# Transfer sizes, buffers and bank choice changed through a two-layer transformer kernel on eight cores

### What is the reference?

```python
xn = layernorm(x)                                   # x: (8, 2048, 1024), one element on each core
s  = L0_attn_ref(xn, ...)                           # 16 heads, latent ranks 256 (k, v) and 512 (q), rope 32, causal
g  = silu(L0_ffn_ref(xn, ...))                      # two layers, below
out = x + s * g

def _layer(x, wqkv, qs, ksc, wo, lg, lb, w1, b1, w2, b2):
    h = shift_token(x)                              # right half of the columns comes from the token before
    q, k, v = split(h @ wqkv)                       # 8 heads of 64
    q, k = rotary_xpos(l2norm(q) * qs, l2norm(k) * ksc)
    x = x + local_attention(q, k, v) @ wo           # window 512, this block and the one before
    h = layernorm(shift_token(x)) * lg + lb
    a, g = split(h @ w1 + b1)                       # 2 x 2730
    return x + (a * gelu(g)) @ w2 + b2
```

### What does the change do?

- Weight transfers are issued in pieces of 1024 columns (1536 for the qkv weights) where one transfer took the whole. The front's last five weights wait for the fourth transpose of x.
- In the attention, residual tiles have six slots, three of them in new room. The shifted right half is loaded into the tile's own slot (before: two slots apart), so that one instruction normalises the tile. Normalising x to start the first layer goes from GpSimd to ScalarE.
- The sum of squares for q and k is taken in two groups of four. GpSimd's rope product is written into the output's place.
- The planner may place the attention's tiles in more banks, counts larger costs for the weight issues, charges an added delay between engines, puts attention blocks 40 ranks apart (before: 50), and ranks several steps otherwise. The order on all engines is computed anew.
- In the last stage tiles 0 to 7 have eight slots of their own in the room of the dead normed input `hA`, tiles 8 to 15 keep the four; x has four slots; silu, the addition and the store go by halves; the order becomes 0, 1, 8, 2, 9, ..., 7, 14, 15.

```diff
+AFTER = {"pe": 0.15, "act": 0.08, "dve": 0.06}
...
-                t = max(t, o.done + (0.0 if o.eng == s.eng and not (o.lag or o.mb) else 0.12))
+                if o.eng == s.eng and not o.mb and o.lag < 1.0:
+                    t = max(t, o.done - o.lag)
+                else:
+                    t = max(t, o.done + 0.12 + AFTER.get(o.eng, 0.0))
...
     add("sp", "zrow", cost=0.8, rank=40, lag=3.0, behind=[("nmx", 0, "k")])
     add("pool", "zero", cost=3.0, rank=-40)
     for i, w in enumerate(("kv", "q", "krope", "kdec", "vdec", "qrope", "qdec")):
-        add("pool", "ldw", w, cost=0.6, rank=-39 + i, mb={"kv": 1, "kdec": 1, "vdec": 1, "qrope": 1}.get(w, 2))
+        add("pool", "ldw", w, cost=1.1 if w in ("kv", "kdec", "vdec", "qrope") else 2.2, rank=-39 + i, mb={"kv": 1, "kdec": 1, "vdec": 1, "qrope": 1}.get(w, 2))
...
     add = p.add
-    add("pool", "ldqkv", l, cost=0.7, rank=base - 60, mb=6.0)
-    add("pool", "ldwo", l, cost=0.6, rank=base + 5, mb=2.0)
+    add("pool", "ldqkv", l, cost=4.4, rank=base - 60, mb=6.0)
+    add("pool", "ldwo", l, cost=2.2, rank=base + 5, mb=2.0)
...
     add("dve", "lgf", l, cost=0.2, rank=base - 4)
     for b in range(4):
-        r = base + b * 50.0
-        one = EVERY if b == 0 else [6, 7]
-        top = [4, 5, 6, 7] if b == 0 else [6, 7]
+        r = base + b * 40.0
+        one = EVERY if b == 0 else [6, 7, 5, 4, 3, 2, 1, 0]
+        top = [6, 7, 5, 4]
...
+            add("act", "nr", l, b, g, cost=1.4, rank=q + 4 + 4 * g, frees=[("ns", l, b, g)])
         for n, ch in enumerate((0, 4, 1, 5, 2, 6, 3, 7)):
-            add("pe", "bc", l, b, ch, cost=mm_cost(512), rank=q + 10 + n * 0.1, gets=(("bc", l, b, ch), 1, one))
-            add("dve", "rn", l, b, ch, cost=0.7, rank=q + 10 + n * 0.1, frees=[("bc", l, b, ch)])
...
-                    gets=(("pvt", l, b, h), 1, [4, 5]) if i == 0 else None)
+                    gets=(("pvt", l, b, h), 1, [4, 5, 6, 7]) if i == 0 else None)
...
             wb = [6, 7] if b < 3 else EVERY
             if l == 0:
-                add("pool", "yx", t, cost=2.4, rank=rr - 6)
+                add("act", "yx", t, cost=1.0, rank=rr - 6)
...
-        add("pool", "ldw2", l, n, cost=0.6, rank=base + 7 * n, mb=0.5 * (m1 - m0))
+        add("pool", "ldw2", l, n, cost=0.55 * (m1 - m0), rank=base + 7 * n, mb=0.5 * (m1 - m0))
...
-            add("pool", "ldw1", l, hh, m, cost=0.55, rank=rr - 35, mb=1.0)
+            add("pool", "ldw1", l, hh, m, cost=1.1, rank=rr - 35, mb=1.0)
...
-        add("act", "si", t, cost=1.2, rank=rr)
+    for t in range(8):
+        add("sp", "ldy2", t, cost=0.4, rank=w - 3 + 3 * t, mb=0.5)
+    for t in FIN:
+        rr = w + 17 * t + 5 if t < 8 else w + 17 * (t - 7) + 9
+        add("sp", "ldxo", t, cost=0.4, rank=rr - 25, mb=0.5)
+        for hf in range(2):
+            add("act", "si", t, hf, cost=0.7, rank=rr - 4)
         for hf in range(2):
             add("pe", "fo", t, hf, cost=mm_cost(512, 8), rank=rr + 2, gets=(("fo", t, hf), 1, EVERY))
             add("dve", "fm", t, hf, cost=0.75, rank=rr + 2, frees=[("fo", t, hf)])
-        add("pool" if t < 14 else "dve", "fa", t, cost=2.3 if t < 14 else 1.25, rank=rr + 3)
-        add("sp", "out", t, cost=0.4, rank=rr + 4, mb=0.5)
+            add("pool" if t < 14 else "dve", "fa", t, hf, cost=1.2 if t < 14 else 0.75, rank=rr + 3)
+            add("sp", "out", t, hf, cost=0.4, rank=rr + 4, mb=0.25)
...
-        for name, n, dt in [("wo", 4096, BF16), ("sqb", 4096, BF16), ("qf", 4096, BF16), ("kf", 6144, BF16),
+        for name, n, dt in [("wo", 4096, BF16), ("sqb", 2048, BF16), ("qf", 4096, BF16), ("kf", 6144, BF16),
                             ("oN", 4096, BF16), ("vf", 9216, BF16), ("selt", 1024, BF16), ("rn", 1024, BF16),
-                            ("pT", 3072, BF16), ("rec", 1024, F32), ("hs", 1024, F32), ("rr", 2048, BF16),
-                            ("t1", 1024, BF16), ("t2", 1024, BF16), ("nl", 512, F32), ("tab", 4096, BF16)]:
+                            ("pT", 3072, BF16), ("rec", 1024, F32), ("rr", 2048, BF16), ("t2", 1024, BF16),
+                            ("ytx", 3072, F32), ("tab", 4096, BF16)]:
...
+    xp = nc.alloc_sbuf_tensor_at("xp", [128, 2048], F32, offset=at["W1"] + 16384)
+    ye = nc.alloc_sbuf_tensor_at("ye", [128, 8192], F32, offset=at["A"])
...
-                h, i = 7, len(items_of(b - 2)) - 1
-                L.wait_ge("sc", l, b - 2, h, i)
-            e.tensor_tensor(out=dst, in0=t2, in1=AT[l]["t1"][:, (n % 2) * 512:(n % 2) * 512 + 512],
-                            op=ALU.add).then_inc(*L.sig("rt2", l, b, ch))
...
             e.activation(out=r, in_=r, func=AF.Exp, bias=0.0, scale=-0.5).then_inc(*L.sig("rs0", t))
+        elif kind == "yx":
+            t, = key
+            y = yt_slot(0, t)
+            L.wait_ge("ldy", 0, t)
+            L.wait_ge("nmr", t)
+            e.activation(out=y, in_=y, func=AF.Identity, bias=nmr0[:, t:t + 1], scale=rsd0[:, t:t + 1]).then_inc(*L.sig("yx", t))
...
             k, = key
             i = ("kv", "q", "krope", "kdec", "vdec", "qrope", "qdec").index(k)
-            e.dma_start(out=fw[k][:, :], in_=W[k]).then_inc(*L.dma(f"D_fw{i}", "ldw", k))
-        elif kind == "yx":
-            t, = key
-            y = AT[0]["yt"][:, (t % 3) * 1024:(t % 3) * 1024 + 1024]
-            L.wait_ge("ldy", 0, t)
...
-            e.dma_start(out=AT[l]["wo"][:, :], in_=w_o[l]).then_inc(*L.dma("D_wo", "ldwo", l))
+            for o in range(0, 4096, 1024):
+                e.dma_start(out=AT[l]["wo"][:, o:o + 1024], in_=w_o[l, :, o:o + 1024]).then_inc(*L.dma("D_wo", "ldwo", l))
...
             else:
                 L.wait_ge("v", l, 3, 3)
                 L.wait_ge("qk", l, 3, 7)
...
             l, t = key
-            if t >= 3:
-                L.wait_ge("sty1", l, t - 3)
-                L.wait_ge("nb", l, t - 3)
+            if t >= 6:
+                L.wait_ge("sty1", l, t - 6)
+                L.wait_ge("nb", l, t - 6)
...
         elif kind == "ldh":
             l, t = key
             L.wait_ge("sty1", l, t)
             if t == 0:
                 L.wait_ge("zrow")
-                room_of_attention(L, l)
             else:
                 L.wait_ge("sty1", l, t - 1)
-            if t >= 2:
-                L.wait_ge("nb", l, t - 2)
-            e.dma_start(out=AT[l]["hs"][:, (t % 2) * 512:(t % 2) * 512 + 512], in_=y1_h[l][t * 128:t * 128 + 128, 512:1024]
-                        ).then_inc(*L.dma(f"D_hs{t % 2}", "ldh", l, t))
+            e.dma_start(out=yt_slot(l, t)[:, 512:1024], in_=y1_h[l][t * 128:t * 128 + 128, 512:1024]
+                        ).then_inc(*L.dma(f"D_hs{t % 6}", "ldh", l, t))
...
             l, t = key
             if l == 1 and t >= 8:
-                u = FIN.index(t)
-                if u >= 4:
-                    L.wait_ge("out", FIN[u - 4])
+                if t >= 12:
...
             t, = key
-            u = FIN.index(t)
-            if u >= 4:
-                L.wait_ge("out", FIN[u - 4])
-            else:
-                for q in (5, 6, 7):
-                    L.wait_ge("sty2", 1, q)
+            L.wait_ge("aa", 1, 1, 21, 1)
+            L.wait_ge("gg", 1, 1, 20, 1)
             L.wait_ge("sty2", 1, t)
-            e.dma_start(out=z_slot(t), in_=y2_h[1][t * 128:t * 128 + 128, :]).then_inc(*L.dma(f"D_yz{FSLOT[t]}", "ldy2", t))
...
             u = FIN.index(t)
-            if u >= 2:
-                L.wait_ge("fa", FIN[u - 2])
+            if u >= 4:
+                for hf in range(2):
+                    L.wait_ge("fa", FIN[u - 4], hf)
+            elif u >= 2:
+                L.wait_ge("aa", 1, 1, 21, 1)
+                L.wait_ge("gg", 1, 1, 20, 1)
...
         elif kind == "out":
-            t, = key
-            L.wait_ge("fa", t)
-            e.dma_start(out=out_t[t * 128:t * 128 + 128, :], in_=z_slot(t)).then_inc(*L.dma(f"D_out{FSLOT[t]}", "out", t))
+            t, hf = key
+            L.wait_ge("fa", t, hf)
+            e.dma_start(out=out_t[t * 128:t * 128 + 128, hf * 512:hf * 512 + 512], in_=z_slot(t, hf * 512, 512)
+                        ).then_inc(*L.dma(f"D_out{4 if t < 8 else t % 4}", "out", t, hf))
...
         return None
 
+    def yt_slot(l, t):
+        h = AT[l]["yt"] if t % 6 < 3 else AT[l]["ytx"]
+        return h[:, (t % 3) * 1024:(t % 3) * 1024 + 1024]
+
     def y_slot(l, t):
         if l == 1 and t >= 8:
...
-    def z_slot(t):
-        return yz[:, FSLOT[t] * 1024:FSLOT[t] * 1024 + 1024]
-
-    def x_slot(t):
-        return FIN.index(t) % 2
+    def z_slot(t, lo=0, n=1024):
+        h, o = (ye, t * 1024) if t < 8 else (yz, t % 4 * 1024)
+        return h[:, o + lo:o + lo + n]
+
+    def z_sem(t):
+        return f"D_yz{t if t < 8 else 8 + t % 4}"
+
+    def x_slot(t, lo=0, n=1024):
+        u = FIN.index(t) % 4
+        return (xo if u < 2 else xp)[:, u % 2 * 1024 + lo:u % 2 * 1024 + lo + n]
...
```

(53 more changed lines are left out.)

134 lines of the change are left out of this document (73 added, 61 removed).

### Where does the old version spend its time?

One profiled execution on the slowest core, in us unless ns is written; L12 is line 12 of the kernel. 1 busy time (PEld: TensorE's weight loads), 2 busy tenths in 40 slices (PEclk: granted clock), 3 DMA queues, 4 the chain that ended last, 5 costly groups with the idle time before them and its releaser, 6 DMA issues.

```text
span 2141.4 us, 27141 instructions; the slowest of 8 cores (2126.7 to 2141.4 us)
## 1 busy us (share of the span) xinstructions
PE 1900.5 (89%) x8418; PEld 788.1 (37%) x8586; DVE 833.1 (39%) x1451; ACT 955.1 (45%) x1375; POOL 424.4 (20%) x409
## 2 busy tenths in 40 slices
PE   0859988888889999999999998887999999999996
PEld 0323332222234444444444433232344444444432
DVE  1745466766442222212222276774432222222013
ACT  0535444554531377731277654565422677222101
POOL 1325362634221000000000062230011000000023
PEclk9989998888699999999999999996899999999998
DMA  9775322142689634444154133227599321662256
GB/s 184 188 165 154 97 68 89 47 106 60 153 172 186 116 79 121 127 82 79 30 131 119 48 94 104 69 74 163 137 193 156 97 86 49 143 115 54 65 164 219
DMA packets 159503, 245.32 MB, mean 115 GB/s; under 512 B 94026, under 2 KB 110938, under 8 KB 158212
## 3 DMA queue, kind: packets, MB, share of 16 engines
q1 hardware_dynamic: 142084, 170.17, 28.0%
q0 software_dynamic: 17280, 73.41, 20.6%
HBM read 239.32 MB, written 60.83 MB: 140 GB/s over the span
## 4 chain that ended last, share of the span: by engine, by line
PE 71%; DVE 8%; DMA 6%; ACT 5%; issue 5%; SPq 2%; POOL 2%; DVEq 0%; ACTq 0%; POOLq 0%
PE P L932 26%; PE P L947 13%; PE P L962 6%; PE P L976 5%; PE P L842 3%; PE P L890 3%; PE P L907 2%; PE P L878 2%; PE P L919 2%; DMA xs<-x 2%; PE P L986 2%; DMA yz<-y_h 2%; SPq L1630 1%; ACT pT L1394 1%; PE P L765 1%
## 5 line engine op out<-in xcount | busy, mean ns | idle before, releaser
L1452 ACT ACTIVATE mT<-P,negc 128x1024 bf16<-128x1024 f32 (+1 forms) x320 | 299.3, 983 | 64.0 <-PE P L962 62.3
L1440 ACT ACTIVATE gl<-P,cols 128x512 bf16<-128x512 f32 (+1 forms) x176 | 120.9, 687 | 446.6 <-PE P L932 430.8
L932 PE MATMUL P<-hB,w 128*128 128x512 bf16 x1349 | 299.8, 382 | 8.2 <-DVE mida L1217 2.9
L932 PE MATMUL P<-hA,w 128*128 128x512 bf16 x1349 | 298.9, 381 | 6.1 <-ACT gl L1440 4.6
L947 PE MATMUL P<-w,mida 128*128 128x512 bf16 x989 | 242.1, 379 | 3.1 <-DVE midb L1217 1.1
L1394 ACT ACTIVATE pT<-P,lgt 128x1024 bf16<-128x1024 f32 (+1 forms) x224 | 171.2, 790 | 107.6 <-PE P L890 54.5
L1217 DVE SCALAR_TENSOR_TENSOR mida<-P,cols,gl 128x512 bf16<-128x512 f32 x128 | 95.9, 750 | 315.5 <-ACT gl L1440 315.5
L932 PEld LDWEIGHTS P<-hB,w 128*128 128x128 bf16 x1376 | 134.6, 98 | 172.6 <-issue 13.6
L932 PEld LDWEIGHTS P<-hA,w 128*128 128x128 bf16 x1376 | 134.2, 98 | 169.6 <-issue 9.8
L1586 POOL DMA_DIRECT2D w<-w x88 | 46.9, 536 | 638.7 <-PE P L932 593.4
L962 PE MATMUL P<-qh,kh 96*128 96x512 bf16 (+3 forms) x640 | 161.5, 348 | 6.1 <-ACT mT L1452 4.3
(11 more groups left out here) (150 smaller groups left out, 2183.6 us busy)
## 6 DMA issues: line engine op xcount, KB each, us to landing
w<-w POOLq DMA_DIRECT2D x104, 512.0 KB, 7.2
y_h<-yt SPq DMA_DIRECT2D x32, 512.0 KB, 3.3
yw<-y_h SPq DMA_DIRECT2D x24, 512.0 KB, 3.9
y_h<-yw SPq DMA_DIRECT2D x24, 512.0 KB, 2.9
xs<-x SPq DMA_DIRECT2D x16, 512.0 KB, 5.9
yt<-x SPq DMA_DIRECT2D x16, 512.0 KB, 4.5
hs<-y_h SPq DMA_DIRECT2D x32, 256.0 KB, 3.7
yt<-y_h SPq DMA_DIRECT2D x16, 512.0 KB, 4.1
```

Of the source, the lines that this page charges most:

```text
L932: i_ = e.matmul(bank((kind, l, hh, m, sp)), FF[l]["w1"][:, n * 2048 + c * 256 + o:n * 2048 + c * 256 + o + 128], hcol(HT[1 - l], c, hh * 1 ...
L1440: e.activation(out=FF[l]["gl"][0:rows[1] - rows[0], n * 512:n * 512 + 512], in_=bank(tile, rows=rows), func=AF.Gelu, bias=lcol(l, "b1g", m ...
L1452: e.activation(out=FF[l]["mT"][:, n * 1024 + lo:n * 1024 + hi], in_=bank(("ms", h, qb, j), hi - lo, lo), func=AF.Exp, bias=negc[:, h:h + 1 ...
```

### How fast was the old version?

| what | value |
|---|---|
| time, median of 3 runs | 2143.5 us (lowest 2142.52) |
| profiled execution, its own time | 2143.06 us |
| span of the profiled core | 2141.4 us (the cores: 2126.7 to 2141.4) |
| TensorE matmuls busy | 1900.5 us, 89% |
| VectorE, ScalarE, GpSimd busy | 833.1, 955.1, 424.4 us |
| mean granted TensorE clock of the profiled core | 0.950 |
| chain that ended last | PE 71%, DVE 8%, DMA 6%, ACT 5%, issue 5%, SPq 2%, POOL 2% |
| DMA | 245.32 MB, mean 115 GB/s |

### What was expected?

TensorE was busy 89% of the span, but transfers and slots were taken to hold it where the change acts. Front 22 + attention 27 + last stage 24 = 73 us off 2143.5, so 2070 us, 2025 to 2115 in 8 of 10 cases.

### Faster or slower?

New time over old: 0.9433, so faster.

| what | before | after |
|---|---|---|
| time, median | 2143.01 us | 2019.61 us (2017.05 to 2025.05) |
| ratio after to before | | 0.9433, 95% interval 0.9404 to 0.9462 |
| profiled execution, its own time | 2143.06 us | 2025.05 us |
| span of the profiled core | 2141.4 us | 2023.5 us |

First the page of the kernel after: busy time by engine, then the chain that ended last by engine.

What follows compares the result with a forecast made beforehand.

Steps and rivals of the forecast that it cites:

- Attention: forecast 27 us: Both attention stages: 12 us in the worst stretch plus 15 us over both layers, together 27 us off.
- a term of 15 us: Attention, both layers: more banks, and normalising moved off GpSimd, take 15 us off; short ScalarE and VectorE waits stay.
- clocks of 0.74 and 0.62: Attention: clock 0.74 at 500 to 550 us with 8.3 us idle, 0.62 at 1450 to 1500 us with 36.1 us busy.
- 12 of the 27 us: Worst stretch, 1450 to 1500 us: a load of the shifted half takes 15.2 us on the chain; 12 us off.
- Front: forecast 22 us: Front: two weights ahead of the first transposes, not seven, in smaller pieces; matmuls start some 10 us earlier; 22 us off.
- a later gap: Front, 100 to 150 us: TensorE busy 29.4 us only, a load of x 24.0 us on the chain; about 12 us off.
- Last stage: forecast 24 us: Last stage: eight slots loaded beforehand remove the 7 to 8 us reload from nearly all rounds; 24 us off, halves included.
- The way to the other side: Recomputed order delays feed-forward or next block, GpSimd delivers rope products late; front and end savings lost, about 2150 us.

### Why was the prediction wrong?

The kernel before took 2143.0 us, the kernel after 2019.6 us (ratio 0.9433, 0.9404 to 0.9462), where 2070 us and at least 2025 were forecast. The direction was right, the size was not, and the step that failed is the one for the attention.

**Attention: forecast 27 us, measured 95 us** (62.5 in the first layer's attention, 32.9 in the second's; medians of the cores). The prediction called most waits there short ones on ScalarE and VectorE, "which stay". They did not stay. It named more banks, inside a term of 15 us, but not the new ranks that make use of them. The main cause of the outcome is the order of work: the new ranks hold back a block's output projection and bring the next block's projections forward, and the wider choice of banks gives both room, so that they fill TensorE's waits, those for the softmax among them. With the ranks alone put back the kernel after gave back 55 us (ratio 0.969, 0.9662 to 0.9719), with the banks alone put back 48 us (two executions, no interval). With only ranks and banks changed in the kernel before, it became 58 us faster (ratio 0.9731, 0.9711 to 0.9750), about half of all that was won; 52 us of it lay in the attention and 10 us in the last stage. In the first attention stage of core 0 TensorE's waits for the softmax steps were 19.3 us in the kernel before, 7.7 us in the kernel after, and 24.5 us there with the old ranks put back. The other waits of that stage, most of them in projecting, normalising and rotating q and k, fell by about as much again.

**The clock was quoted and not priced.** The prediction named clocks of 0.74 and 0.62 in the attention and gave them no term. Nearly half of the attention's 95 us was clock: on core 0 idle time fell by 47 us over both stages, and the busy time of as good as the same matmuls by another 47 us, with the granted clock from 0.83 to 0.95 and from 0.90 to 0.94 (medians of the cores: 52 and 42 us). No single wait of TensorE in the first attention stage of the kernel before was longer than 2.6 us, and yet the clock was at its lower level, 1.2 GHz, in these 30 us of core 0 (window and length in us; busy us with instruction counts of TensorE, its weight loads, VectorE, ScalarE, GpSimd; granted clock, DMA share, GB/s):

```profile
540.00:550.00 10.00, 9.55 (x31) 2.19 (x30) 2.54 (x9) 6.07 (x10) 0.00 (x0) 0.50 1.05 172
550.00:560.00 10.00, 8.51 (x27) 2.06 (x28) 4.73 (x12) 6.67 (x10) 3.78 (x1) 0.50 0.85 259
560.00:570.00 10.00, 6.64 (x23) 1.58 (x22) 6.17 (x15) 6.81 (x13) 0.16 (x1) 0.50 0.45 103
```

Many short waits went with a low clock here, and fewer of them with a full one: in the first attention stage the median core was at the lower level for 97 us with 50 us idle in the kernel before, for 64 with 43 with the old ranks put back, for 51 with 42 with the old banks, and for 26 with 19 in the kernel after. In the second stage it was 58 us with 42 idle before and 64 with 36 with the old ranks, so the idle time alone does not give the clock. The Trainium skill, in "TensorE: Matmul & The Clock Gate", section "A second HAM failure mode: psum-queue depth-cycling", tells of a kernel in which frequent small idle times between groups of matmuls make the clock swing between its two levels, at a cost in throughput; by that account removing short waits is worth more than their sum, and the trace agrees, with 47 us beside 47.

Not every low clock is of this kind. With whole weight transfers put back, four of the eight cores had a granted clock of 0.81 for 153 to 161 us of the first attention stage, in which they waited for 14 to 20 us only. They took 252 to 258 us for it, the other four 227 to 240 us. No run shows what sets that value.

**Buffers: smaller than they looked.** Of the forecast's 27 us for the attention, the slots, the load in place and the move off GpSimd were named reasons beside the banks. With three slots instead of six the kernel took 2029.3 us, with the normalising back on GpSimd 2026.8 us: about 6 and 4 us by the ratios, which their intervals do not resolve. Each lengthened the first attention stage by 12 to 14 us and shortened the next by 6 to 7. Nor did the load in place remove the long wait near the end of the second attention stage, to which 12 of the 27 us were given: a transpose of 15.9 us stood on the chain there afterwards, where a load of 15.2 us had stood.

**Front: forecast 22 us, measured 9 us.** The forecast had the matmuls start 10 us earlier and a later gap shrink by 12 us. The first matmul did start 20 us earlier (at 34.9 instead of 54.8 us, median of cores), more than forecast, but the front ended only 9 us earlier. Up to 150 us core 0 moved the same bytes as before, 180 instead of 181 GB/s, with the DMA engines 0.90 and 0.87 busy, and TensorE's waits came to the same sum. Before, they were 54.5 us for the first transpose and 19.3 us for a step of ScalarE; after, 36.6 us for the first transpose, 17.5 and 12.5 us for two steps of VectorE, and 4.9 us for weights that had been put off. Between 50 and 100 us the matmuls were busy 26.4 us instead of 40.9, at a clock of 0.80 instead of 1.0. With whole weight transfers instead of pieces the front ended no later (261.6 us against 266.5), so the pieces are not what made the start quicker.

**The pieces cost time.** The forecast counted them as a help. With whole weight transfers put back the kernel took 2015.5 and 2017.0 us, 3 us less than the kernel after. That difference hides more, because of the four cores with a clock of 0.81: the other four took 1981 us (median), where the four cores of the kernel after that never had 0.81 took 2006 us. So without that clock the pieces cost some 25 us (one execution of each kernel), 10 of them in the second feed-forward up to the first W_O matmul.

**Last stage: forecast 24 us, measured 24 us from the first W_O matmul to the end, and 5 us given back ahead of it.** With slots of their own no reload behind a store stood on the chain any more, and the stage fell from 143.9 to 119.7 us, as forecast. No run took the slots out by themselves, though, and with ranks and banks alone changed in the kernel before the stage was 10.5 us shorter with the old slots: part of the 24 us may be order. The step not seen: the eight early residual loads, of 512 KB each, are now in flight together with the output weights, whose last of eight pieces landed 27.7 us after its issue on core 0 (median of the pieces 20.0 us), and TensorE waited 10.7 us. With one whole transfer they landed in 16.5 us and there was no wait. In the kernel before one transfer with nothing beside it took 15.7 us. The Trainium skill, in "DMA: Bandwidth & Descriptors", section "Issuing engines are not separate DMA queues", says that transfers issued by different engines run on the same 16 DMA engines and interleave there. The trace agrees: between 1860 and 1895 us SyncE's transfers took 45.0% of the time of the 16 engines and GpSimd's 41.0%. A residual load of 512 KB took 16.4 us among seven others and the weights, against 6.6 to 8.1 us for a reload of that size in the kernel before.

**The way to the other side**, by which GpSimd's many more weight issues or the new order would give everything back (about 2150 us), did not come: GpSimd issued 220 transfers of feed-forward weights instead of 104, but in neither attention stage of core 0 did TensorE have a wait for GpSimd. The milder form of it came in the pieces, above.

**What stays open.** The second attention stage won 33 us, of which ranks and banks alone give 12. The slots give 3, the delays in the planner none, and the pieces cost some 4: with the planner's delays and issue costs as before the kernel took 2051 us, but this stage was 2 us shorter. The other 18 us, net of the pieces, belong to parts that no run took out by themselves (sums in groups of four, the rope product in place, one normalising instruction, the load in place) or to these together with the order. That ranks or banks taken out singly give back 20 to 23 us there speaks for parts that work only together.

### What carries over to other kernels?

Where a stage's idle time is many short waits for another engine, look first at what independent work stands just before and behind the stage and whether it has a buffer to go to; moved in between, it was worth 58 of the 123 us here, and the removed reloads at most 24. The two parts of such a move, the order and the buffers for it, are worth little one without the other, so try them together. Price a stretch with a low granted clock as time of its own: its busy matmuls shorten too when the short waits go. Read the clock core by core before you compare two kernels by their slowest core. When transfers are moved to an earlier point, check what the next needed transfer then shares the DMA engines with.

### What did the runs show of the hardware that was not expected?

Splitting a transfer of 2 MB into eight did not let it pass faster, but slower, beside eight loads of 512 KB: the last piece landed 24.1 to 27.7 us after its issue over the eight cores, and the whole one after 15.9 to 19.8 us. TensorE's clock was at its lower level for 30 us with no wait longer than 2.6 us in the stage. And beside 1.0 and 0.5 there was a granted clock of 0.81, on pairs of cores of a die whose other pair had 1.0: cores 0, 1, 4 and 5 in one kernel, 2 and 3 or 6 and 7 in others, for up to 161 us of a stage, with TensorE busy 49.3 of 50 us.
